# Routed results accumulated in DRAM by an indirect transfer, one zeroed row per token

## The chip, the cores and the metric

The kernel runs on one core of one Trainium2 chip. The metric is device time in microseconds (us) of one execution; the median of the runs is compared. Engines are called as the profile calls them: PE (TensorE), PEld (its weight loads), DVE (VectorE), ACT (ScalarE), POOL (GpSimd) and SP (SyncE, which only issues transfers here). A "q" behind a name is that engine's sequencer.

## The reference

A graph-attention layer with a residual, then a mixture of experts with a residual, for 64 graphs of 128 nodes with 256 features, so 8192 tokens:

```python
x = x + gnn(layernorm(x), adj, W, a)        # attention over 128 nodes, output [out, h]
xf = layernorm(x).reshape(-1, 256)
shared_out = swiglu(xf @ shared_gate_up.T) @ shared_down.T
affinity = sigmoid(xf @ gate_w.T)                          # 16 experts
_, sel = top_k(affinity + expert_bias, 3)                  # 3 experts a token
gating = affinity[sel] / (affinity[sel].sum() + 1e-9)
routed_out = sum_k gating[k] * expert_out[sel[k]]          # swiglu experts, 256 -> 2*256 -> 256
x = x + shared_out + routed_out
```

An expert gets as many tokens as the routing gives it; the inputs make this very uneven.

## The kernel before, in words

**Stage one** handles the tokens in 16 groups of four tiles of 128 tokens (`stages`, a software pipeline in which each engine runs parts of several groups in turn). It computes attention, normalises, transposes, gets the logits, and DVE's `route0` to `route12` choose three experts a token. For each choice the token's row is written to that expert's list in DRAM, `lists`: Pool issues 12 indirect transfers per group (line 497), each of 128 rows. A row holds 256 features, 16 tags (where the result of this choice goes, line 896, from lines 883 and 888) and 16 gate values: 288 floats, 1152 bytes. The buffer `x2` is double; ACT's normalisation (line 636) waits until the scatters of the group two before have landed. Beside it the expert weights are split in a high and a low part and stored in DRAM: SP loads (line 382) and stores (line 388) one expert per step.

**Between the stages** DVE and PE build a `table` (lines 950 to 990, transposes on line 1143): for each of 208 list slots its expert, first row in `lists`, whether weights are to be loaded, and where in the ring they lie. Slots belong to experts in order; a slot is a tile of 128 rows, and rows behind an expert's last are pad rows.

**The list stage** runs over the 208 slots (`each_tile`), unrolled by eight in a hardware loop. Engines run the parts of several slots per step. In step j: SP loads the rows of slot j+3 (line 426) when `take_dest` of slot j-1 is done (`s_dest`) and PE has transposed that slot's rows; PE multiplies slot j by gate and up weights (lines 1172 to 1174, three products each), transposes the hidden tile of j-1 (line 1190), multiplies j-2 by the down weights, and transposes the rows of j+2 (line 1154); ACT scales the result of j-3 by its gate (line 681) into one of four buffers `ysb`, after the scatter of four slots before has landed (`s_ys`) and `take_dest` has given the gate; Pool scatters the result of j-3 (line 522) and runs `take_dest` of j+2 (lines 515 to 517: reads the expert's number from the table, copies destination and gate). SP also loads the weights of later experts when a slot is its expert's first (line 435). The result of choice k of a token goes to row 3*token + k of `routed`; pad rows have a number out of bounds and go nowhere.

**The shared stage** runs over the 64 tiles with the shared expert's weights. SP waits until all scatters have landed, then loads three rows per token (line 465, 384 KB a tile, four buffers `yr`); Pool adds the three (line 533, twice a tile); DVE adds that and the shared expert's result to X1 (lines 1021 and 1024); SP stores (line 468). At the end each engine drains (line 92).

## Time and profile before

| | us |
|---|---|
| median of 3 runs | 1138.9 |
| lowest and highest | 1137.78, 1142.23 |
| span of the profiled execution | 1137.2 |
| PE busy | 928.9 |
| POOL busy | 591.7 |
| stage one and table, about | 0 to 408 |
| list stage, about | 408 to 967 |
| shared stage, about | 967 to 1137 |

The span is that of one profiled execution, from its first to its last instruction. A busy time counts an engine's work, not its sequencer's (waits, register operations, loads of registers, branches), which the rows by line show apart. An engine with idle time can still be late because its sequencer is.

### The profile page before, as it was taken

How to read it: one execution, taken by the hardware profiler on the slowest of the kernel's cores; microseconds unless marked ns; L12 is line 12 of the kernel's file. 1: busy time of each engine (PE TensorE's matmuls, PEld its weight loads, DVE VectorE, ACT ScalarE, POOL GpSimd, SP SyncE). 2: the span in 40 equal slices, each digit the busy share in tenths (PEclk: the TensorE clock that was granted, in tenths of full speed). 3: DMA queues.
4: the chain of work that ended last, by engine and by line, in shares of the span. 5: the costliest groups of instructions: out<-in, count | busy, mean ns of one | idle time of the engine just before them, and what ended most of it. 6: DMA issues, size and time to landing. Idle time of an engine off the chain costs nothing.

```text
span 1137.2 us, 27160 instructions
## 1 busy us (share of the span) xinstructions
PE 928.9 (82%) x5661; PEld 814.5 (72%) x5662; DVE 630.6 (55%) x2159; ACT 578.4 (51%) x1571; POOL 591.7 (52%) x981
## 2 busy tenths in 40 slices
PE   2575675575672269999999999999889999899996
PEld 2475565564562247888888888888768888788885
DVE  3586776776674323444444444444334444688886
ACT  3474464464461134555555555555445556455553
POOL 2227557657656724555545545445435554566654
PEclk9786766766765579999999999999999999999998
DMA  7855655644648375333343433334644331777775
GB/s 252 289 187 188 218 181 183 225 179 177 230 178 288 128 265 200 111 110 108 112 152 120 167 108 108 112 108 156 226 160 144 108 102 38 208 209 203 208 207 149
DMA packets 80562, 193.40 MB, mean 170 GB/s; under 512 B 14094, under 2 KB 51598, under 8 KB 76432
## 3 DMA queue, kind: packets, MB, share of 16 engines
q1 hardware_dynamic: 57872, 129.95, 36.8%
q0 software_dynamic: 21504, 61.90, 14.5%
q10 hardware_dynamic: 1152, 1.18, 0.3%
q8 instruction: 12, 0.20, 0.1%
q14 instruction: 22, 0.18, 0.1%
HBM read 103.43 MB, written 91.64 MB: 172 GB/s over the span
## 4 chain that ended last, share of the span: by engine, by line
PE 62%; DMA 11%; POOL 8%; DVE 8%; issue 6%; ACT 2%; SPq 2%; ACTq 0%; POOLq 0%; DVEq 0%
PE bank L1172 16%; PE bank L1173 15%; PE bank L1174 15%; POOL lists L497 8%; PE bank L1154 5%; PE bank L1190 5%; DMA lists<-ring,pos 5%; DMA ring<-split_w 2%; DMA xs<-lists 2%; PE bank L1128 2%; PE bank L1120 1%; DVE ring L729 1%; PE bank L1110 1%; ACT ring L636 1%; DMA ring<-routed 1%
## 5 line engine op out<-in xcount | busy, mean ns | idle before, releaser
L522 POOL DMA_INDIRECT routed<-ysb,dest x208 | 204.4, 983 | 267.6 <-issue 222.3
L497 POOL DMA_INDIRECT lists<-ring,pos x192 | 192.6, 1003 | 132.1 <-DVE pos L932 76.4
L669 ACT ACTIVATE hTh<-bank 128x256 fp32r<-128x256 f32 x272 | 104.5, 384 | 257.8 <-PE bank L1190 257.8
L1005 DVE TENSOR_TENSOR hTl<-bank,hTh 128x256 fp32r<-128x256 f32 x272 | 115.1, 423 | 209.5 <-ACT hTh L669 209.0
L1172 PE MATMUL bank<-ring,xTh 128*128 x416 | 184.5, 444 | 1.6 <-issue 1.5
L999 DVE TENSOR_TENSOR xTl<-bank,xTh 128x256 fp32r<-128x256 f32 x272 | 114.8, 422 | 113.6 <-ACT xTh L664 111.7
L1173 PE MATMUL bank<-ring,xTl 128*128 x416 | 166.4, 400 | 0.0
L1174 PE MATMUL bank<-ring,xTh 128*128 x416 | 165.1, 397 | 0.0
L664 ACT ACTIVATE xTh<-bank 128x256 fp32r<-128x256 f32 x272 | 104.5, 384 | 96.2 <-PE bank L1154 96.2
L1172 PE MATMUL bank<-ring,hTh 128*128 x416 | 134.5, 323 | 0.0
L533 POOL TENSOR_TENSOR ring<-ring 128x256 f32<-128x256 f32 x128 | 99.2, 776 | 64.1 <-DMA ring<-routed 59.1
L1154 PE MATMUL bank<-cs,xs 128*128 128x128 f32 x544 | 105.1, 275 | 26.6 <-DMA xs<-lists 26.5
L1011 DVE TENSOR_TENSOR hid<-bank,gate 128x256 f32<-128x256 f32 x272 | 113.3, 417 | 19.6 <-ACT gate L674 19.2
L1173 PE MATMUL bank<-ring,hTl 128*128 x416 | 116.8, 281 | 0.0
L1174 PE MATMUL bank<-ring,hTh 128*128 x416 | 116.5, 280 | 0.0
L1190 PE MATMUL bank<-cs,hid 128*128 128x128 f32 x544 | 104.5, 274 | 4.6 <-DVE hid L1011 4.6
L1190 PEld LDWEIGHTS bank<-cs,hid 128*128 128x128 f32 x544 | 76.3, 141 | 42.8 <-DVE hid L1011 5.2
L674 ACT ACTIVATE gate<-bank 128x256 f32<-128x256 f32 x272 | 102.5, 377 | 1.3 <-PE bank L1174 1.3
L1120 PE MATMUL bank<-cs,ring 128*128 128x128 f32 x128 | 25.1, 360 | 93.1 <-ACT ring L636 93.1
L681 ACT ACTIVATE ysb<-bank,gate_j 128x256 f32<-128x256 f32 x208 | 97.8, 470 | 3.8 <-POOL gate_j L517 3.5
L1174 PEld LDWEIGHTS bank<-ring,xTh 128*128 128x128 f32 x416 | 79.0, 190 | 19.6
L1172 PEld LDWEIGHTS bank<-ring,xTh 128*128 128x128 f32 x416 | 79.4, 191 | 12.9 <-issue 3.2
(146 smaller groups left out, 1977.4 us busy)
## 6 DMA issues: line engine op xcount, KB each, us to landing
xs<-lists SPq DMA_DIRECT2D x208, 144.0 KB
split_w<-ring SPq DMA_DIRECT2D x16, 1536.0 KB, 6.1
ring<-split_w SPq DMA_DIRECT2D x16, 1536.0 KB
ring<-routed SPq DMA_DIRECT2D x64, 384.0 KB, 3.9
ring<-in_weights SPq DMA_DIRECT2D x17, 768.0 KB, 8.1
X<-in_x POOLq DMA_DIRECT2D x16, 512.0 KB, 4.8
out<-X SPq DMA_DIRECT2D x64, 128.0 KB, 3.7
routed<-ysb,dest POOLq DMA_INDIRECT x208
```

The costliest lines, as they stand in the source:

```text
L497: nc.gpsimd.indirect_dma_start(out=lists, out_offset=bass.IndirectOffsetOnAxis(ap=pos[p][:, i:i + 1], axis=0), in_=x2[p][:, j, :], in_offs ...
L522: nc.gpsimd.indirect_dma_start(out=routed, out_offset=bass.IndirectOffsetOnAxis(ap=dest[u][:, 0:1], axis=0), in_=ysb[u % 4][:], in_offset= ...
L664: nc.scalar.activation(xTh[:, u % 2].rearrange("p k t -> p (k t)"), p_xT[u % 2][:, 0:D], ACT.Copy).then_inc(s_xh, 1)
L669: nc.scalar.activation(hTh[:, u % 2].rearrange("p k t -> p (k t)"), p_hT[u % 2][:, 0:FF], ACT.Copy).then_inc(s_hh, 1)
L999: nc.vector.tensor_tensor(xTl[:, u % 2].rearrange("p k t -> p (k t)"), p_xT[u % 2][:, 0:D], xTh[:, u % 2].rearrange("p k t -> p (k t)").bi ...
L1005: nc.vector.tensor_tensor(hTl[:, u % 2].rearrange("p k t -> p (k t)"), p_hT[u % 2][:, 0:FF], hTh[:, u % 2].rearrange("p k t -> p (k t)").b ...
L1011: nc.vector.tensor_tensor(hid[:, u % 2], p_gu[u % 2][:, FF:WIDE], gate[:, u % 2], ALU.mult).then_inc(s_hid, 1)
L1154: last = nc.tensor.transpose(p_xT[u % 2][:, k * P:(k + 1) * P], xs[u % 4][:, k * P:(k + 1) * P], ident)
L1172: nc.tensor.matmul(dst, xh, wh, start=first, stop=False)
L1173: nc.tensor.matmul(dst, xl, wh, start=False, stop=False)
L1174: return nc.tensor.matmul(dst, xh, wl, start=False, stop=last_one)
L1190: last = nc.tensor.transpose(p_hT[u % 2][:, k * P:(k + 1) * P], hid[:, u % 2, k * P:(k + 1) * P], ident)
```

## The change

The three results of a token are no longer kept apart. `routed` has one row per token (and 128 spare rows for pad rows); SP zeroes it during stage one (17 transfers), and Pool's scatter adds to the row (`compute_op=ALU.add`). As two experts may add to the same token, the first tile of an expert waits until the scatters of the three slots before have landed; the table gets a fifth value that says which slots are first. For other slots the same instructions wait for a value that is four slots lower. The tag is one number per token, so rows of the lists shrink to 273 floats (1092 bytes). In the shared stage SP loads 128 KB a tile, and Pool adds nothing. The diff, cut at `...`:

```diff
...
 
 REGION = TOKENS + P
 
-TAG, GATE = D, D + E
-ROW = D + 2 * E
+TAG, GATE = D, D + 1
+ROW = D + 1 + E
 LIST_ROWS = E * REGION + P
-NO_ROW = 4 * TOKENS * TOP
 
 
 SLOTS = (TOKENS * TOP + E * (P - 1)) // P
...
 C_ONE = C_PAD + ROW
 C_MOVE = C_ONE + E
 C_ALL = C_MOVE + E
+VALUES = 5
+ZERO_TILES = 4
 
 
 GROUP_SCATTERS = GS * TOP
...
     c[:, C_LOW:C_LOW + P] = p[:, None] < p[None, :]
     c[:, C_IOTA:C_IOTA + E] = np.arange(E)
     c[:, C_BASE:C_BASE + E] = np.arange(E) * REGION
-    c[:, C_TAG:C_TAG + GS] = TOP * (P * np.arange(GS)[None, :] + p[:, None]) - 1
+    c[:, C_TAG:C_TAG + GS] = P * np.arange(GS)[None, :] + p[:, None]
     c[:, C_TILE:C_TILE + 2] = P * np.arange(2)[None, :] + p[:, None]
-    c[:, C_PAD + TAG:C_PAD + GATE] = NO_ROW
+    c[:, C_PAD + TAG] = TOKENS + p
     c[:, C_ONE:C_ONE + E] = 1.0
 
     place = 2 * WX * (np.arange(E + 1) % RING)
...
 
         lists = nc.dram_tensor("lists", [LIST_ROWS, ROW], F32).ap()
         split_w = nc.dram_tensor("split_w", [E, P, 2, WX], F32).ap()
-        routed = nc.dram_tensor("routed", [TOKENS * TOP, D], F32).ap()
-        routed_t = routed.rearrange("(t p k) d -> t p (k d)", p=P, k=TOP)
+        routed = nc.dram_tensor("routed", [TOKENS + P, D], F32).ap()
+        routed_t = routed.rearrange("(t p) d -> t p d", p=P)
 
 
         X1 = sb("X1", [P, TILES, D], F32)
...
         ring = sb("ring", [P, RING, 2, WX], F32R)
         shared = sb("shared", [P, 2, WX], F32R)
 
-        table = sb("table", [1, 4, 2 * P], I32)
+        table = sb("table", [1, VALUES, 2 * P], I32)
         counts_i = sb("counts_i", [1, E], I32)
 
 
...
         topi = sb("topi", [P, GS, 8], U32)
         topf = sb("topf", [P, GS, TOP], F32)
         taken = sb("taken", [P, GS, E], BF16)
-        tag1 = sb("tag1", [P, GS, E], F32)
-        tag2 = sb("tag2", [P, GS, E], F32)
         sel = sb("sel", [P, GS, E], F32)
         den = sb("den", [P, 3, GS], F32)
         before = sb("before", [P, 2, E], BF16)
...
         ended = sb("ended", [P, 2, E], F32)
         tmp2 = sb("tmp2", [P, 2, E], F32)
         ej = sb("ej", [P, 8, 2], F32)
-        tv = sb("tv", [P, 4, 2], F32)
+        tv = sb("tv", [P, VALUES, 2], F32)
         tmp3 = sb("tmp3", [P, 2, E], F32)
 
 
...
         hTl = sb("hTl", [P, 2, KF, P], F32R)
         ysb = [sb(f"ysb_{i}", [P, D], F32) for i in range(4)]
 
-        yr = ring[:, 0].rearrange("p h c -> p (h c)").bitcast(F32).rearrange("p (u c) -> p u c", u=4)
+        yr = ring[:, 0].rearrange("p h c -> p (h c)").bitcast(F32).rearrange("p (u c) -> p u c", u=12)
 
 
         bank = [ctx.enter_context(nc.psum_tensor(f"bank{i}", [P, 512], F32)) for i in range(8)]
...
         s_dest = sem("dest_ready")
         s_ys = [sem(f"result_scattered{i}") for i in range(4)]
         s_yl = [sem(f"routed_loaded{i}") for i in range(4)]
-        s_acc = sem("routed_added")
+        s_zero = sem("routed_cleared")
         s_fin = sem("tile_finished")
         s_store = sem("stored")
 
...
 
             load_weights(0)
 
+            def clear_routed(b, p, r):
+
+                rows = routed[bass.ds((ZERO_TILES * P) * b, ZERO_TILES * P), :].rearrange("(t p) d -> p t d", p=P)
+                zeros = pad[:, 0:D].unsqueeze(1).to_broadcast([P, ZERO_TILES, D])
+                sp.dma_start(rows, zeros).then_inc(s_zero, 16)
+
             def expert_weights(e, p, r):
                 load_weights(later(e, 1))
                 store_weights(e, p, r)
 
-            stages(sp, (3, expert_weights))
+            stages(sp, (3, expert_weights), (0, clear_routed))
+            sp.dma_start(routed[TOKENS:TOKENS + P, :], pad[:, 0:D]).then_inc(s_zero, 16)
 
 
             sp.wait_ge(s_wout[0], 16 * (E // 2))
...
 
                 wait(pool, s_ys[u % 4], 16 * (r - 1))
                 e = pool.value_load(table[0:1, 0, bass.ds(j, 1)], min_val=0, max_val=E - 1)
-                nc.gpsimd.tensor_copy(dest[u][:], xs[u % 4][:, bass.ds(e + TAG, 1)])
+                nc.gpsimd.tensor_copy(dest[u][:], xs[u % 4][:, TAG:TAG + 1])
                 nc.gpsimd.tensor_copy(gate_j[u][:], xs[u % 4][:, bass.ds(e + GATE, 1)]).then_inc(s_dest, 1)
 
-            def scatter_y(j, u):
+            def behind_last_expert(j, u, r):
+
+                if isinstance(j, int) and j < 8:
+                    for d in range(1, min(j, 3) + 1):
+                        pool.wait_ge(s_ys[(u - d) % 4], 16 * ((j - d) // 4 + 1))
+                    return
+                first = pool.value_load(table[0:1, 4, bass.ds(j, 1)], min_val=0, max_val=1)
+                landed = [pool.to_reg(16 * (r + (u % 4 - d) // 4) + 16 * first) for d in range(1, 4)]
+                pool.wait_ge(s_const, 16 * CONSTS)
+                for d in range(1, 4):
+                    pool.wait_ge(s_ys[(u - d) % 4], landed[d - 1])
+
+            def scatter_y(j, u, r):
                 wait_alone(pool, s_y, j + 1)
                 pool.wait_ge(s_dest, j + 1)
+                behind_last_expert(j, u, r)
                 nc.gpsimd.indirect_dma_start(
                     out=routed, out_offset=bass.IndirectOffsetOnAxis(ap=dest[u][:, 0:1], axis=0),
-                    in_=ysb[u % 4][:], in_offset=None, bounds_check=TOKENS * TOP - 1,
-                    oob_is_err=False).then_inc(s_ys[u % 4], 16)
-
-            def add_routed(t, u, r0):
-
-                pool.wait_ge(s_yl[u % 4], 16 * r0 + 16)
-                for k in range(1, TOP):
-                    if k > 1:
-                        pool.wait_ge(s_acc, (TOP - 1) * t + k - 1)
-                    nc.gpsimd.tensor_tensor(yr[:, u % 4, 0:D], yr[:, u % 4, 0:D], yr[:, u % 4, k * D:(k + 1) * D],
-                                            ALU.add).then_inc(s_acc, 1)
+                    in_=ysb[u % 4][:], in_offset=None, compute_op=ALU.add).then_inc(s_ys[u % 4], 16)
 
             pool.wait_ge(s_rows, 1)
+            pool.wait_ge(s_zero, 16 * (GROUPS + 1))
 
             take_dest(0, 0, 0)
             take_dest(1, 1, 0)
 
             def step_b(j, u, r, in_b):
                 if kind(j, in_b, -3) == "list":
-                    scatter_y(j - 3, (u - 3) % 8)
+                    scatter_y(j - 3, (u - 3) % 8, r + (u % 4 - 3) // 4)
                 if kind(j, in_b, 2) == "list":
                     take_dest(j + 2, (u + 2) % 8, r + (u % 4 + 2) // 4)
-                if kind(j, in_b, -3) == "shared":
-                    add_routed(j - 3 - SLOTS, (u - 3) % 8, r + (u % 4 - 3) // 4 - SLOTS // 4)
 
             each_tile(pool, step_b)
 
...
             def route8(a, p, r):
                 dve.wait_ge(s_rt[7], a + 1)
                 nc.vector.tensor_tensor(sel[:], taken[:], aff[:], ALU.mult)
-                nc.vector.tensor_reduce(newly[:], taken[:].rearrange("p j e -> p e j"), AX_X, ALU.add)
-                nc.vector.scalar_tensor_tensor(tag1[:], onehot[:, :, 2], 2.0, taken[:], ALU.mult,
-                                               ALU.add).then_inc(s_rt[8], 1)
+                nc.vector.tensor_reduce(newly[:], taken[:].rearrange("p j e -> p e j"), AX_X,
+                                        ALU.add).then_inc(s_rt[8], 1)
 
             def route9(a, p, r):
                 dve.wait_ge(s_rt[8], a + 1)
-                nc.vector.tensor_tensor(tag2[:], tag1[:], onehot[:, :, 1], ALU.add)
                 with nc.allow_low_precision("whole numbers up to 64"):
                     nc.vector.tensor_tensor(before[:, 1 - p], before[:, p], newly[:], ALU.add)
                 nc.vector.tensor_reduce(den[:, 0], sel[:], AX_X, ALU.add).then_inc(s_rt[9], 1)
...
             def route10(a, p, r):
 
                 dve.wait_ge(s_rt[9], a + 1)
-                nc.vector.tensor_tensor(x2[p][:, :, TAG:GATE], tag2[:],
-                                        tagbase[:].unsqueeze(2).to_broadcast([P, GS, E]), ALU.add)
+                nc.vector.tensor_copy(x2[p][:, :, TAG:GATE], tagbase[:].unsqueeze(2))
                 nc.vector.tensor_scalar(den[:, 1], den[:, 0], 1e-9, None, ALU.add).then_inc(s_rt[10], 1)
 
             def route11(a, p, r):
                 dve.wait_ge(s_rt[10], a + 1)
-                nc.vector.tensor_scalar(tagbase[:], tagbase[:], float(TOP * GS * P), None, ALU.add)
+                nc.vector.tensor_scalar(tagbase[:], tagbase[:], float(GS * P), None, ALU.add)
                 nc.vector.reciprocal(den[:, 2], den[:, 1]).then_inc(s_rt[11], 1)
 
             def route12(a, p, r):
...
             nc.vector.tensor_scalar(ej[:, 6], ej[:, 0], float(E - RING), None, ALU.is_le)
             nc.vector.tensor_scalar(tv[:, 0], ej[:, 0], float(E - 1), None, ALU.min).then_inc(s_tb, 1)
             dve.wait_ge(s_tb, 9)
+            nc.vector.tensor_scalar(ej[:, 7], ej[:, 0], float(E), None, ALU.is_equal)
             nc.vector.scalar_tensor_tensor(ej[:, 5], ej[:, 2], float(P), ej[:, 4], ALU.mult, ALU.add)
             nc.vector.tensor_tensor(tv[:, 2], ej[:, 3], ej[:, 6], ALU.mult).then_inc(s_tb, 1)
             dve.wait_ge(s_tb, 10)
+            nc.vector.tensor_tensor(tv[:, 4], ej[:, 3], ej[:, 7], ALU.max)
             nc.vector.tensor_scalar(tv[:, 1], ej[:, 5], float(E * REGION), None, ALU.min).then_inc(s_tb, 1)
             dve.wait_ge(s_tb, 12)
             nc.vector.tensor_copy(table[:, 0:2].rearrange("p v j -> p (v j)"), bank[6][0:1, :])
-            nc.vector.tensor_copy(table[:, 2:4].rearrange("p v j -> p (v j)"), bank[5][0:1, :]).then_inc(s_rows, 1)
+            nc.vector.tensor_copy(table[:, 2:4].rearrange("p v j -> p (v j)"), bank[5][0:1, :])
+            nc.vector.tensor_copy(table[:, 4], bank[4][0:1, 0:2 * P]).then_inc(s_rows, 1)
 
             def weights_in(j):
 
...
                 nc.vector.tensor_tensor(hid[:, u % 2], p_gu[u % 2][:, FF:WIDE], gate[:, u % 2],
                                         ALU.mult).then_inc(s_hid, 1)
 
-            def finish(j, u):
+            def finish(j, u, r):
 
                 t = j - SLOTS
                 xt = X1[:, bass.ds(t, 1)].squeeze(1)
-                dve.wait_ge(s_acc, (TOP - 1) * (t + 1))
+                dve.wait_ge(s_yl[u % 4], 16 * (r + 1))
 
                 dve.wait_ge(s_xsh, t + 1)
-                nc.vector.tensor_tensor(xt, yr[:, u % 4, 0:D], xt, ALU.add).then_inc(s_fin, 1)
+                nc.vector.tensor_tensor(xt, yr[:, u % 4], xt, ALU.add).then_inc(s_fin, 1)
                 dve.wait_ge(s_fin, 2 * t + 1)
                 dve.wait_ge(s_dn, j + 1)
                 nc.vector.tensor_tensor(xt, p_y[u % 2][:, 0:D], xt, ALU.add).then_inc(s_fin, 1)
...
 
             def step_b(j, u, r, in_b):
                 if kind(j, in_b, -3) == "shared":
-                    finish(j - 3, (u - 3) % 8)
+                    finish(j - 3, (u - 3) % 8, r + (u % 4 - 3) // 4 - SLOTS // 4)
                 if kind(j, in_b, -1):
                     hidden_low(j - 1, (u - 1) % 8)
                 if kind(j, in_b, 0):
...
             pe.wait_ge(s_pos[3], GROUPS)
             nc.tensor.matmul(bank[7][:, 0:E], ones, before[:, GROUPS % 2], start=True, stop=True).then_inc(s_cnt, 1)
             pe.wait_ge(s_tb, 11)
-            for v in range(4):
+            for v in range(VALUES):
                 for h in range(2):
                     at0 = (v % 2) * 2 * P + h * P
                     last = nc.tensor.transpose(bank[6 - v // 2][0:1, at0:at0 + P], tv[:, v, h:h + 1], ident)
```

## Rows read from the trace of the kernel before

**Rows 1.** The page: span and engine totals (busy us, share, instructions).

```profile
span 1137.2 us, 27160 instructions
...
PE 928.9 (82%) x5661; PEld 814.5 (72%) x5662; DVE 630.6 (55%) x2159; ACT 578.4 (51%) x1571; POOL 591.7 (52%) x981
```

**Rows 2.** Busy us by stretch: length, PE, PEld, DVE, ACT, POOL, clock, DMA, GB/s.

```profile
705.00:720.00 15.00, 15.00 (x96) 13.09 (x95) 6.82 (x18) 8.41 (x24) 7.39 (x19) 1.00 0.29 89
440.00:780.00 340.00, 340.00 (x2139) 297.35 (x2138) 158.14 (x402) 190.15 (x535) 172.36 (x402) 1.00 0.36 119
780.00:835.00 55.00, 45.83 (x270) 39.06 (x269) 20.06 (x51) 24.28 (x68) 21.93 (x51) 0.96 0.63 223
...
980.00:1120.00 140.00, 140.00 (x883) 122.48 (x882) 119.74 (x276) 78.14 (x220) 85.12 (x110) 1.00 0.77 206
```

**Rows 3.** Chain of work in stage one: start us, us, what.

```profile
158.18 0.13 DVE tag L883
...
163.01 0.99 POOL lists L497
...
178.08 8.09 DMA lists<-ring,pos
...
205.37 0.99 POOL lists L497
```

**Rows 4.** Pool by line, 440 to 780, then 640.8 to 643.3: ns min/median/max, first to last.

```profile
L521 POOLq EVENT_SEMAPHORE  x134: 42/824/1097, 440.2 to 778.8; - x134
...
L515 POOLq FUSED_REGOPS  x3: 46/51/152, 640.8 to 643.0; - x3
L515 POOLq TENSOR_LOAD <-table x2: 285/286/288, 640.9 to 643.0; - x2
...
L522 POOL DMA_INDIRECT routed<-ysb,dest x2: 981/982/982, 640.8 to 643.1; - x2
...
L522 POOLq MOVE  x1: 29/29/29, 642.3 to 642.3; - x1
...
L104 POOLq EVENT_SEMAPHORE  x1: 43/43/43, 642.9 to 642.9; - x1
...
L109 POOLq ALU_OP  x1: 32/32/32, 641.7 to 641.7; - x1
```

**Rows 5.** Pool's timeline at a stall: start us, us, instruction, idle before it.

```profile
709.20 0.98 POOL L522 DMA_INDIRECT routed<-ysb,dest  x1 [1.25 <-issue]
...
714.42 0.99 POOL L522 DMA_INDIRECT routed<-ysb,dest  x1 [3.93 <-issue]
...
716.06 0.98 POOL L522 DMA_INDIRECT routed<-ysb,dest  x1 [0.34 <-issue]
```

**Rows 6.** Transfers by line: issues, median us from issue to landing.

```profile
lists<-ring,pos POOLq DMA_INDIRECT x192, 2.5
```

**Rows 7.** Chain of work at the border of the stages.

```profile
964.54 2.10 DMA routed<-ysb,dest
966.72 3.36 DMA ring<-routed
...
970.15 0.73 POOL ring L533
```

**Rows 8.** Chain of work at the table.

```profile
389.98 1.88 PE bank L1143 x8
```

**Rows 9.** Transfers issued from 135.0 to 139.5: KB, us to landing.

```profile
split_w<-ring SPq DMA_DIRECT2D x1, 1536.0 KB, 6.6
```

**Rows 10.** Pool's timeline at the start of the list stage: scatters of slots 0 and 7.

```profile
419.90 1.00 POOL L522 DMA_INDIRECT routed<-ysb,dest  x1 [2.26 <-ACT ysb L681]
...
442.14 0.98 POOL L522 DMA_INDIRECT routed<-ysb,dest  x1 [1.38 <-issue]
```

**Rows 11.** The end, line 92.

```profile
L92 POOLq DRAIN  x1: 8932/8932/8932, 1128.0 to 1128.0; - x1
...
L92 SPq DRAIN  x1: 13/13/13, 1131.7 to 1131.7; - x1
```

## Blind prediction of the time after the change

> **What bounds the kernel now.** I read first the span and the engine totals [rows 1], then engine busy time and clock cut at the stage borders [rows 2], then the chain of work inside each stage, and last what Pool's sequencer does between its instructions. In the list stage TensorE is busy 340.0 us of 340 at a granted clock of 1.00; there nothing else can set the pace. One slot takes 2.54 us. Pool looks half idle there (172 of 340 us), but that is its engine; its sequencer is another matter. The shared stage is the same (140.0 of 140). Outside these, 9.2 us are lost at 780 to 835 (small experts, whose weight loads start there), some at the border of the two stages, and some at the end. Stage one (0 to 408 us) is bound by a loop: twelve list scatters on Pool, the landing of the last, normalisation, transposes, logits, routing, scatters again; the chain starts such a round at 163.01 and at 205.37 [rows 3], 42.4 us for two groups.
>
> **Pool in the list stage: free time.** Pool must issue the scatter of a tile when ACT has written it. Its wait for that (line 521) lasts 824 ns in the median and 42 at least [rows 4]: so per slot its sequencer has 0.78 us to spare of 2.54. The same number comes from the other side: after a stall of 5.2 us (709.20 to 714.42) Pool's next step takes 1.64 us [rows 5], and two more 1.70. That stall cost TensorE nothing (15.00 busy of 15.00 [rows 2]), so a lag of 2.7 us is hidden. How much more is hidden I work out from the code: the load of slot j+3 waits for take_dest(j-1), which Pool does in its step j-3; TensorE needs the rows in its step j+1, four steps or 10.2 us later. Less a landing of some 2.5 us (that of a list scatter, also 128 rows [rows 6]) and Pool's own scatter and copies ahead of it (0.98 us [rows 5], and 0.31) this leaves about 6 us of cover.
>
> **What each step gains on Pool's sequencer.** Behind the wait for the tile, so not under it, come a second value_load, three register sums, and waits for a constant and three registers. The value_load of line 515 is 51, 288 and 152 ns [rows 4], and with a check and the gaps between them 0.6 us. A register operation on line 109 is 32 ns, one of line 515 46 [rows 4], each with some 35 ns to the next; three come to 0.24 us (0.08 if packed in one instruction, 0.48 if each takes two). The waits: one instruction of 43 ns on line 104 carries a wait for a register, again with its gap; two are 0.17 (one: 0.09). Taken away are the sum in the index of line 516, an operation of that kind (0.1 us), and the 29 ns move ahead of the scatter (0.06 with its gap). Net: 0.6 + 0.24 + 0.17 - 0.1 - 0.06 = 0.85 us, between 0.6 and 1.1. I round the surplus over 0.78 down to 0.05 us per slot; its ends are -0.18 and +0.32. What is queued behind it: take_dest, on which the row loads of SP and ACT's result wait.
>
> **The waits between experts.** Only the first tile of an expert waits for the landings before it; for others the register names landings four to seven tiles back, for which ACT's result has waited anyhow. Running the reference's own routing on its inputs gives 64, 14, 64, 1, 6, 15, 17 and 14 tiles for the eight experts that get any and one each for the eight that get none: 203 tiles. First tiles are slots 64, 78, 142, 143, 149 to 151, 166 to 170, 187, 188 and 202; the unused slots 203 to 207 wait too, and so do slots 1 to 7 by the constant branch. That is 27. The price: a plain scatter lands 2.10 us after its start [rows 7]. An accumulating one also reads its row first; no row shows it. Below, nothing more (2.1); above, one whole load of rows, 3.36 us [rows 7], on top: 5.5. I take 2.9, near to the two scatter rows (2.10 and 2.5 [rows 6, 7]). From the move to the scatter's start is 0.8 us (642.3 to 643.1 [rows 4]), so landing comes 3.7 us after it, and the next scatter is due after 2.6: 1.1 us exposed, between 0.3 and 3.7. The Trainium skill (DMA: Bandwidth & Descriptors, Latency and other measured facts) puts an access to HBM at 0.2 us on average and 2 us at high load. By it, as an estimate, the landing would be 2.3 to 4.1 us and the exposed part up to 2.3; the sum here goes by the rows above.
>
> **The sum, from the span of 1137.2 (median 1138.9, so 1.7 more).**
> Stage one: line 883 (0.13 us [rows 3]) and the like line 888 leave DVE's part of the chain and line 896 shrinks, 0.3 us in each of 8 rounds, -2.4. The table gets two more transposes (a quarter of 1.88 us [rows 8]) and one more copy, +0.8. The zero stores of 512 KB sit between the store of split weights and the next load on SP's queue. That store of 1536 KB takes 6.6 us to land beside a list scatter's 8.1 [rows 3, 9], so 512 KB more could delay that landing by 2.2 us in each of 8 rounds (+18); or, being in packets of 1 KB that alternate with Pool's, let it through sooner (-8). I take +1. Rows of the lists are 5% shorter: 0. Together -0.6.
> Start: slots 1 to 7 pass at 0.8 + 2.9 + 0.1 = 3.8 us each, slot 7 at 419.9 + 26.6 = 446.5 and not 442.1 [rows 10]: 4.4 us of lag.
> Slots 8 to 141: 134 x 0.05 = 6.7, two waits 2.2, and the stall of Pool that is absorbed today, 2.7; with the lag 16.0, less 6 of cover: +10.
> Slots 142 to 202: the 9.2 us that TensorE waits anyhow [rows 2] give the cover back; then 51 x 0.05 and eight waits of 1.1, 11.4 less 6: +5.4.
> Border: the shared stage may begin only when the last scatter has landed (the chain goes through it [rows 7]), so nothing covers it: five waits 5.5, the longer step 0.85, the slower landing 0.8, the 6 us of lag that cover held: +13.2. Gained: Pool's two additions, 0.73 each [rows 7], 1.5, and a load of 128 KB and not 384, 3.36 down to some 2.3: -2.6. Net +10.6.
> Shared stage: 128 additions leave Pool, and 256 KB per tile leave the queues, but TensorE is full there: 0. They are cover for nothing.
> End: Pool's drain starts at 1128.0, lasts 8.9 us and ends 5.3 us after SP's at 1131.7 [rows 11]. With Pool idle for the whole shared stage I expect it long done: -5.3 (0 if it is a fixed cost of the end), and -0.5, as DVE need not wait for Pool's last addition.
> 1138.9 - 0.6 + 10 + 5.4 + 10.6 - 5.8 = 1158.5, say **1158**.
>
> **The rivals.**
> (1) *Pool's step stays under its slack* (net 0.6 to 0.75). Then waits are caught up between experts and only the border is left: five waits 1.5 to 5.5, 0.6 and 0.8 of longer step and landing, less 2.6: about +2; with -0.6 and -5.8 this is 1135; with a lag of the cluster 166 to 170 carried over, up to 1141. For it: register operations seem packed (one 42 to 50 ns instruction holds several). Against: the load alone takes four fifths of the slack.
> (2) *Faster*: the same, with zero stores that let list scatters through, -8: 1127 to 1133. For it: every removed item is real, and the end drain alone is 0.5%.
> (3) *The landing decides*: an accumulating scatter at 5.5 us exposes 3.7 us at every wait, 2.6 more than in the sum; 15 of the 27 lie outside stretches where TensorE waits anyhow: +39, 1200. It decides from about 3.5 us of landing. The Trainium skill (DMA: Bandwidth & Descriptors, Rules for kernel authors) demands this wait: an accumulate beside another access of the same bytes loses one; so it can't be had cheaper by dropping it. No run here shows that.
> (4) *Stage one is hit* by the zero stores: +18, 1175.
> (5) *The change doesn't do what it says*: if accumulation made Pool's descriptor work longer than 2.2 us per scatter (0.98 now), the engine itself would be the bound, and every slot would pay.
>
> **How the numbers follow.** Likeliest, Pool's sequencer just over its slack: 0.45. (3), (4), (5) or a surplus near its upper end, all slower: 0.2. (1): 0.22, mostly within 0.5%. (2): 0.13. Half a per cent is 5.7 us, about what a measurement of this kernel can tell from none. Slower 0.65, same 0.2, faster 0.15. The range goes from (2) at 1131 to 1200, where a surplus of 0.25 us per slot (185 x 0.2 above mine, +37) ends; its own range for the likeliest case is 1146 to 1180.
>
> **What would show it.** Right: in the list stage line 521's wait falls to its floor of 42 ns, Pool's scatters start over 2.56 us apart, TensorE drops below full; the waits on s_ys last about 1 us at first tiles; Pool's drain is done early. Wrong: line 521 still waits 0.1 us or more and TensorE stays full (rival 1); waits on s_ys over 2 us (rival 3); a round of stage one longer than 42.4 us (rival 4).

## The result, and the profile after

| us | before | after |
|---|---|---|
| median | 1139.0 | 1195.4 |
| lowest and highest | 1137.8, 1142.2 | 1190.7, 1197.3 |
| span of the profiled execution | 1137.2 | 1194.4 |

The ratio is 1.0469, 95% interval 1.0442 to 1.0495: 56 us slower, where 19 were forecast. The summary page of the kernel after, to be read against [rows 1]; the last line is a group of instructions with its count, busy us, mean ns of one, and idle us before them:

```profile
span 1194.4 us, 27949 instructions
...
PE 945.8 (79%) x5663; PEld 823.5 (69%) x5664; DVE 611.2 (51%) x2130; ACT 580.2 (49%) x1571; POOL 614.8 (51%) x853
...
L541 POOL DMA_INDIRECT routed<-ysb,dest x208 | 325.2, 1564 | 214.5 <-issue 116.9
```

Pool has 128 additions less to do and is busier all the same: its scatter takes 1564 ns instead of 0.98 us [rows 5].

**Where it went, by place.** I took the start of TensorE's transposition of each of the 272 tiles from both traces (line 1154 before, 1162 after) and subtracted. Tiles 0 to 207 are the slots of the list stage, the others the shared stage's, of which TensorE can begin six before the border holds it.

| stretch | after minus before at its end, us | gained or lost in it | forecast |
|---|---|---|---|
| stage one, to tile 0 | +5.0 | +5.0 | -0.6 |
| tiles 0 to 140 | +26.3 | +21.3 | +10 |
| tiles 140 to 213 | +48.5 | +22.2 | +5.4 |
| border, tiles 213 to 214 | +63.0 | +14.5 | +10.6 |
| shared stage, to tile 271 | +63.0 | 0.0 | 0 |
| the end (spans: 1194.4 - 1137.2) | +57.2 | -5.8 | -5.8 |

Engine busy time of the kernel after in the stretch of the list stage that [rows 2] also has, same columns:

```profile
440.00:780.00 340.00, 325.94 (x1999) 282.44 (x1998) 147.06 (x374) 178.96 (x500) 236.87 (x378) 0.98 0.63 111
```

TensorE was full for 340.0 of 340 us; now 14 are missing from the same stretch, and the DMA engines are busy 0.63 of the time instead of 0.36, for slightly fewer bytes (111 GB/s for 119).

**One such loss, step by step.** Pool's timeline (start us, us, instruction, idle before it) around slot 78, the first tile of the third expert:

```profile
641.61 1.56 POOL L541 DMA_INDIRECT routed<-ysb,dest  x1 [1.16 <-issue]
...
646.09 1.56 POOL L541 DMA_INDIRECT routed<-ysb,dest  x1 [2.60 <-DMA routed<-ysb,dest]
...
648.46 1.56 POOL L541 DMA_INDIRECT routed<-ysb,dest  x1 [0.49 <-issue]
```

and the chain of work behind TensorE there (start us, us, what):

```profile
641.61 3.74 DMA routed<-ysb,dest
...
647.25 0.61 POOL dest L522
...
650.29 0.35 SPq L441
650.78 0.33 SPq L427
651.43 8.34 DMA xs<-lists
659.82 0.33 PE bank L1162
```

The scatter of slot 77 starts at 641.61 and lands 3.74 us later. That of slot 78 starts at 646.09, a step of 4.48 us where the next is 2.37: the wait exposes 2.0 us or so (Pool's wait on line 535 lasts 1.96 us at slot 64 and 1.99 here). Then take_dest runs (line 522); SP, which waits for it, issues the load of the next expert's weights (line 441, 1536 KB) and half a microsecond later the rows of a coming tile (line 427). These rows land after 8.34 us instead of 2.5, and TensorE stands. Before, the same weight load stood ahead of the same rows, but Pool had been on time, so that its cover (some 6 us by the prediction, some 8 by b_seq below) lay under it. The same chain around slot 64 has `609.48 8.57 DMA xs<-lists`. A stand also costs more than its length: behind that one, from 618 to 622 us, the granted clock is 0.50, the lower of the two levels, and TensorE's products take 0.43 us each instead of 0.23. Tile 74 starts 6.9 us late by it, tile 75 another 2.4.

The border, chain of work (start us, us, what), against [rows 7]:

```profile
1019.56 3.70 DMA routed<-ysb,dest
...
1024.01 3.80 DMA routed<-ysb,dest
...
1028.55 3.63 DMA routed<-ysb,dest
1032.26 2.12 DMA ring<-routed
```

Each unused slot waits for the landing of the one before, one after another, 4.5 us from one scatter to the next. The end, against [rows 11] (ns min/median/max, first to last):

```profile
L93 POOLq DRAIN  x1: 6592/6592/6592, 1029.6 to 1029.6; - x1
```

Pool's drain is over at 1036.2 and no longer ends the kernel.

### The profile page after: what moved, and what is told of

Read it like the earlier page. It is cut to its first block, busy times and chain, and to the rows that moved or that the text cites. A ratio compares the mean times of both kernels' runs of the same rounds, so it can differ in the third digit from the quotient of the medians.

```text
span 1194.4 us, 27949 instructions
## 1 busy us (share of the span) xinstructions
PE 945.8 (79%) x5663; PEld 823.5 (69%) x5664; DVE 611.2 (51%) x2130; ACT 580.2 (49%) x1571; POOL 614.8 (51%) x853
## 3 DMA queue, kind: packets, MB, share of 16 engines
q10 hardware_dynamic: 1152, 1.12, 0.4%
## 4 chain that ended last, share of the span: by engine, by line
PE 41%; DMA 22%; issue 12%; POOL 8%; DVE 7%; POOLq 5%; ACT 2%; SPq 2%; ACTq 0%; DVEq 0%
PE bank L1180 10%; PE bank L1182 10%; PE bank L1181 10%; DMA routed<-ysb,dest 7%; POOL lists L503 6%; DMA lists<-ring,pos 5%; DMA X<-in_x 4%; DMA xs<-lists 3%; PE bank L1162 3%; PE bank L1198 3%; PE bank L1136 3%; DMA ring<-split_w 2%; POOLq L531 2%; POOLq L521 2%; PE bank L1128 1%
## 5 line engine op out<-in xcount | busy, mean ns | idle before, releaser
L541 POOL DMA_INDIRECT routed<-ysb,dest x208 | 325.2, 1564 | 214.5 <-issue 116.9
L1013 DVE TENSOR_TENSOR hTl<-bank,hTh 128x256 fp32r<-128x256 f32 x272 | 115.5, 425 | 243.3 <-ACT hTh L677 243.2
L1180 PE MATMUL bank<-ring,xTh 128*128 x416 | 187.2, 450 | 5.3 <-issue 4.8
L1182 PE MATMUL bank<-ring,xTh 128*128 x416 | 167.8, 403 | 0.0
L522 POOL CAST dest<-xs 128x1 int32<-128x1 f32 x208 | 154.5, 743 | 20.4 <-issue 15.0
L523 POOL COPY gate_j<-xs 128x1 f32 x208 | 152.6, 734 | 0.0
L1180 PE MATMUL bank<-ring,hTh 128*128 x416 | 136.0, 327 | 0.0
L1182 PE MATMUL bank<-ring,hTh 128*128 x416 | 118.1, 284 | 0.0
L1162 PEld LDWEIGHTS bank<-cs,xs 128*128 128x128 f32 x544 | 66.4, 142 | 58.1 <-DMA xs<-lists 57.9
```

The costliest lines, as they stand in the source:

```text
L522: nc.gpsimd.tensor_copy(dest[u][:], xs[u % 4][:, TAG:TAG + 1])
L523: nc.gpsimd.tensor_copy(gate_j[u][:], xs[u % 4][:, bass.ds(e + GATE, 1)]).then_inc(s_dest, 1)
L541: nc.gpsimd.indirect_dma_start(out=routed, out_offset=bass.IndirectOffsetOnAxis(ap=dest[u][:, 0:1], axis=0), in_=ysb[u % 4][:], in_offset= ...
L1013: nc.vector.tensor_tensor(hTl[:, u % 2].rearrange("p k t -> p (k t)"), p_hT[u % 2][:, 0:FF], hTh[:, u % 2].rearrange("p k t -> p (k t)").b ...
L1162: last = nc.tensor.transpose(p_xT[u % 2][:, k * P:(k + 1) * P], xs[u % 4][:, k * P:(k + 1) * P], ident)
L1180: nc.tensor.matmul(dst, xh, wh, start=first, stop=False)
```

## The experiments

All "tile" numbers below are starts of transpositions minus those of the kernel before, from one profiled execution each. This table gathers them; "list stage" is tile 213 less tile 0. Tile 0 carries a difference that is no version's: the first list scatter starts between 77.3 and 83.0 us (before 78.3, after 81.8, b_seq 81.5, though b_seq changes nothing ahead of it). Where stage one matters I give the time from that scatter to tile 0: 330.3 us before, 331.8 after.

| version | ratio [95%] | tile 0 | tile 140 | tile 213 | tile 214 | list stage |
|---|---|---|---|---|---|---|
| after | 1.0469 [1.0442, 1.0495] | +5.0 | +26.3 | +48.5 | +63.0 | +43.5 |
| b_seq | 1.0273 [1.0224, 1.0321] | +3.7 | +26.0 | +35.2 | +36.0 | +31.5 |
| b_acc | 0.9953 [0.9927, 0.9979] | -8.4 | -7.0 | -3.6 | -2.9 | +4.8 |
| b_clear | 0.9906 [0.9879, 0.9934] | -8.6 | -6.8 | -8.4 | -7.4 | +0.2 |
| a_plain | 1.0186 [1.0139, 1.0234] | +4.9 | +15.2 | +24.7 | +31.2 | +19.8 |
| a_planes | 1.0175 [1.0131, 1.0219] | +14.2 | +19.6 | +26.1 | +26.5 | +11.9 |
| a_light | 1.0235 [1.0198, 1.0273] | +3.6 | +13.4 | +23.7 | +37.1 | +20.1 |
| a_row288 | 1.0412 [1.0359, 1.0466] | -0.9 | +18.4 | +42.1 | +56.4 | +43.0 |
| a_if | 1.0398 [1.0364, 1.0431] | +0.5 | +18.6 | +39.0 | +53.4 | +38.5 |
| a_tail | 1.0332 [1.0292, 1.0373] | +3.9 | +23.8 | +45.9 | +45.8 | +42.0 |
| c_all | 1.0133 [1.0094, 1.0172] | -1.8 | +9.9 | +25.3 | +24.8 | +27.1 |
| c_swap | 1.0088 [1.0061, 1.0114] | -2.7 | +6.9 | +21.7 | +22.7 | +24.4 |
| c_best | 1.0021 [1.0001, 1.0041] | -8.0 | -1.1 | +13.2 | +14.0 | +21.2 |

### The sequencer's share alone: b_seq

The kernel before, with the load, the register sums and the register waits ahead of each scatter; the fifth value is always 0.

```diff
+                first = pool.value_load(table[0:1, 4, bass.ds(j, 1)], min_val=0, max_val=1)
+                landed = [pool.to_reg(16 * (r + (u % 4 - d) // 4) + 16 * first) for d in range(1, 4)]
+                pool.wait_ge(s_const, 16 * CONSTS)
+                for d in range(1, 4):
+                    pool.wait_ge(s_ys[(u - d) % 4], landed[d - 1])
```

> The kernel before, plus only the sequencer work of the change on Pool: the load of a fifth table value (always 0 here), three register sums and the waits, all for landings that are long past. Plain scatters, three rows a token. Theory W (the waits between experts and the landing of the accumulating scatter, 3.8 us, cost the time; the added register work alone just fits in the 2.54 us of a slot, as the 2.51 us mean of Pool's steps after the change suggests): at most +8 us, 1139 to 1147, with TensorE nearly full in the list stage. Rival S (Pool's register work is what costs): +25 us or more.

It took 1173.3 us. A step of Pool takes 2.71 us, the mean of eight; the kernel after makes the like in 2.51, as it drops the sum of line 516 and the move of the bounds. So 2.54 is the edge, and 0.2 us per slot decide. At 0.17 over it, Pool's scatters fell from 1.4 us behind their place at slot 12 to 8.1 us at slot 41 (2.7 of them in one stall of Pool), where their place is the distance from TensorE's transposition of the same tile in the kernel before. TensorE lost 0.3 us in that time: the cover is some 8 us, a little more than the 6 that I had worked out. From there TensorE paid 0.17 us a slot (+6.6 at tile 40, +10.6 at tile 64). Then the weight load behind slot 64 cost 7.4 us at once (+11.1 at tile 70, +18.5 at tile 75), though nothing here waits for a landing: such a load hurts as soon as the cover is spent, whatever has spent it.

The larger of the two answers holds, but for this version. In the kernel after, the step of 2.51 is under the edge, but by 0.03 us: a lag of 2 us would take 67 slots to make up.

### Accumulation and zero stores alone: b_acc and b_clear

b_acc is the kernel before with three zeroed rows per token, and an adding scatter without waits; b_clear has the zero stores alone.

```diff
+            def clear_routed(b, p, r):
+                rows = routed[bass.ds((12 * P) * b, 12 * P), :].rearrange("(t p) d -> p t d", p=P)
+                zeros = pad[:, 0:D].unsqueeze(1).to_broadcast([P, 12, D])
+                sp.dma_start(rows, zeros).then_inc(s_zero, 16)
...
-                    oob_is_err=False).then_inc(s_ys[u % 4], 16)
+                    oob_is_err=False, compute_op=ALU.add).then_inc(s_ys[u % 4], 16)
```

> The kernel before, with its scatters accumulating into three zeroed rows a token (so 1536 KB of zero stores per group in stage one, three times those of the change), no waits between experts, no added register work. Theory W: in the list stage the 3.8 us landings and the 1.56 us scatters on Pool are hidden, under +5 us from slot 0 to the border, apart from some us at weight loads; stage one is longer by what three times the zero stores cost. Rival A (the accumulating transfers themselves, with one packet of 1 KB per row, cost the time): +20 us or more in the list stage.

> The kernel before with the zero stores of 1536 KB per group and nothing else of the change: plain scatters, no waits between experts, Pool's sums kept. Theory (the stores' packets of 1 KB let Pool's list scatters land earlier, and that is what made the version with zeros and accumulation 0.5% shorter): stage one 8 us shorter than before, rounds of 40.3 us instead of 42.3, and the whole 8 to 11 us shorter, 1130 us, since the 5 us that accumulation cost at weight loads fall away. Rival (the gain came from somewhere else, such as the run's own start): stage one within 2 us of before, total 1140.

Accumulation without waits costs 4.8 us in the whole list stage, though the scatter takes 1.56 us of Pool and the DMA share is 0.68: TensorE stays at 339.5 of 340. Both expectations of the list stage hold (under +5, and the 5 us gone in b_clear). Stage one, which the zero stores were to lengthen, came out shorter. And more stores made the kernel faster: b_clear is at 1130.7 us, 0.94% under the kernel before, as its theory said, and is the fastest of all. Its chain of work in stage one (start us, us, what):

```profile
161.93 13.79 DMA ring<-in_weights
...
196.34 6.81 DMA lists<-ring,pos
```

This list scatter at a group's end lands after 6.81 us instead of 8.09 [rows 3], and from 150 to 245 us the chain is for 57% the stream of weights and no longer the loop through the lists. Two groups follow each other in 40.0 us (first scatters at 243.2 and 283.2) instead of 42.4. The rival, a lucky start, is out: both versions begin their first scatters later than the kernel before (81.8 and 82.5 us for 78.3), and from there to tile 0 take 318.2 and 317.7 us instead of 330.3. So the gain is in stage one, but the theory's reason for it is not borne out. List scatters issued from 130 to 400 us (count, median us to landing), before and in b_acc, whose stage one is that of b_clear:

```profile
lists<-ring,pos POOLq DMA_INDIRECT x160, 2.5
...
lists<-ring,pos POOLq DMA_INDIRECT x164, 6.2
```

The stores do not let the scatters through sooner; in the median they land later. What does shorten the stage stays open, and no run varied the size of the packets alone.

### The changed kernel without adding: a_plain

```diff
-                    in_=ysb[u % 4][:], in_offset=None, compute_op=ALU.add).then_inc(s_ys[u % 4], 16)
+                    in_=ysb[u % 4][:], in_offset=None).then_inc(s_ys[u % 4], 16)
```

> The changed kernel with plain instead of accumulating scatters (so the last expert's result stays in a token's row, not the sum of three); all waits and register work kept. Theory W: a wait between experts costs 0.3 to 0.7 us instead of 2.0, landings under weight loads are shorter; 1155 to 1170. Rival S: 1190 or more, since Pool's sequencer does the same work.

1163.6 us, as its first theory said: the waits stay, and a landing of some 2.4 us instead of 3.7 gives back 24 of the 43.5 us of the list stage. Accumulation costs 5 us by itself and 24 under these waits: what is dear is their product.

### Without real waits: a_planes

Four zeroed tensors in turn, no wait for a landing that isn't long past, and one tensor of the four read in the end, so that three parts of the sum are left out.

```diff
-                landed = [pool.to_reg(16 * (r + (u % 4 - d) // 4) + 16 * first) for d in range(1, 4)]
+                landed = [pool.to_reg(16 * (r + (u % 4 - d) // 4) + 0 * first) for d in range(1, 4)]
...
-                    out=routed, out_offset=bass.IndirectOffsetOnAxis(ap=dest[u][:, 0:1], axis=0),
+                    out=planes[u % 4], out_offset=bass.IndirectOffsetOnAxis(ap=dest[u][:, 0:1], axis=0),
```

> The changed kernel with the wait between experts made needless: slot j adds into one of four zeroed tensors, j mod 4, so two adds to one row are always four slots apart and already ordered by the reuse of ysb. The register work stays (its result is for landings long past), the constant branch of slots 1 to 7 is gone; the shared stage reads one of the four tensors only (the other three parts of the sum are left out); zero stores are four times as many. Theory W2 (register work alone fits since two small operations left Pool's step; waits, and landings of 3.8 us and more with no cover left, cost the time): from slot 0 to 213 at most 10 us over the kernel before, instead of 43.5, and a border of 5 to 8 us instead of 19. Rival A (accumulating transfers cost it): 25 us or more in the list stage.

The list stage loses 11.9 us instead of 43.5 and the border 0.4 instead of 14.5. That is a little over the 10 us of the theory, and far from the rival. But not all of these 31.6 us are the waits'. The register work was not kept whole: with the factor 0 a part of the sums is gone, eight slots have 45 fused register operations on Pool's sequencer and not 53, and the step falls to 2.41 us at best instead of 2.51. a_if, below, has the waits and a step of 2.42, and loses 38.5; so the fair price of the waits in the list stage is some 26.6 us. Four times the zero stores put tile 0 at +14.2, 9 us behind the changed kernel's, which is why the total of 1162.1 us looks less good.

### The weight loads: a_light

```diff
-                    sp.dma_start(ring[:, bass.ds((e + RING - 1) % RING, 1)].squeeze(1).bitcast(F32),
-                                 split_w[bass.ds(e + RING - 1, 1)].squeeze(0)).then_inc(s_w, 16)
+                    sp.dma_start(ring[:, bass.ds((e + RING - 1) % RING, 1)].squeeze(1)[:, :, 0:64].bitcast(F32),
+                                 split_w[bass.ds(e + RING - 1, 1)].squeeze(0)[:, :, 0:64]).then_inc(s_w, 16)
```

> The changed kernel with the weight loads of the list stage cut from 1536 KB to 64 KB each (only the first 64 columns of each of the two halves are loaded, so the results of later experts are not the reference's). Theory (the jumps after slots 64 and 78 come from the waits meeting a weight load once the cover is spent: row loads and accumulating scatters land in 5 to 9 us then): the slot times keep the start's +5 us and then grow by the bare waits alone, +8 to +12 us at slot 140 instead of +26, and less than +25 at slot 213 before the border; total 1160 to 1172. Rival (the waits and the longer step alone make the jumps, whatever the queue carries): slot 140 at +20 or more, total 1190.

1170.2 us and +23.7 at tile 213, as the theory said; +13.4 at tile 140 is a little over its +8 to +12. The loads are all but gone, and the list stage loses 20.1 us instead of 43.5. Some of this the kernel before would gain too (TensorE waits 9.2 us at 780 to 835 there [rows 2]), so the clean figure is that of tiles 0 to 140: 9.8 instead of 21.3. Landings of the adding scatter, 440 to 780 us, in the kernel after and then in a_light:

```profile
DMA to landing us min/median/max: 3.5/3.8/8.8
```

```profile
DMA to landing us min/median/max: 3.5/3.8/4.3
```

The median is the same; the tail of 8.8 us is the weight load's.

### Stage one and rows of 1092 bytes: a_row288

```diff
-TAG, GATE = D, D + 1
-ROW = D + 1 + E
+TAG, GATE = D, D + E
+ROW = D + 2 * E
```

> The changed kernel with rows of 288 floats in the lists (1152 bytes, as before) instead of 273 (1092 bytes); the tag stands in 16 columns again. Theory U (rows that start off a 64-byte boundary write slowly; list scatters at 396 to 410 us land after 5 to 7 us, before it was 2.5 to 3.3): the list stage starts 3 us sooner, 1191 to 1193. Rival: no difference, 1195.

1189.0 us, 2 us under what the theory gave. The medians differ by 6.4 us, though the two intervals overlap. The stage itself is clearer: from the first list scatter to tile 0 it takes 325.9 us instead of 331.8, and the other versions bear this out (c_all and c_swap, with rows of 1152 bytes, 325.7 and 325.9; a_if, a_tail, a_light and a_plain, with 1092, from 330.5 to 332.5). Landings of the list scatters issued from 384 to 404 us, first with rows of 1092 bytes (after), then of 1152:

```profile
DMA to landing us min/median/max: 2.5/5.3/7.7
```

```profile
DMA to landing us min/median/max: 2.5/3.0/3.9
```

The Trainium skill (DMA: Bandwidth & Descriptors, How a descriptor splits into AXI transactions) has a transfer cut at every multiple of 256 bytes of its address. By it, as an estimate, a row of 1092 bytes takes 5.25 in the mean and one of 1152 takes 5: the sign agrees, but 5% is not 5.3 us for 3.0, nor the 4.0 for 2.9 that the scatters issued from 160 to 340 us take. What else slows the shorter rows stays open.

### Cheaper registers, fewer waits: a_if and a_tail

a_if branches over the waits; a_tail lets only true first tiles wait (not slots 1 to 7, nor the unused ones) and sends pad rows out of bounds.

```diff
-                landed = [pool.to_reg(16 * (r + (u % 4 - d) // 4) + 16 * first) for d in range(1, 4)]
-                pool.wait_ge(s_const, 16 * CONSTS)
-                for d in range(1, 4):
-                    pool.wait_ge(s_ys[(u - d) % 4], landed[d - 1])
+                with pool.If(first == 1):
+                    for d in range(1, 4):
+                        pool.wait_ge(s_ys[(u - d) % 4], 16 * (r + (u % 4 - d) // 4) + 16)
...
-            nc.vector.tensor_tensor(tv[:, 4], ej[:, 3], ej[:, 7], ALU.max)
+            nc.vector.tensor_tensor(tv[:, 4], ej[:, 3], ej[:, 7], ALU.is_gt)
```

> The changed kernel with the register sums and waits of ordinary slots put behind a branch: the table value is loaded, and only where it is 1 are the three waits made. Pool's ordinary step shortens by 0.3 us or so, from a mean of 2.51 to 2.2, so that the lag after a wait is made up within some ten slots. Theory W2 (what makes the waits and the weight loads visible is that Pool never makes up its lag): 15 to 25 us faster than the change, 1170 to 1180. Rival (the waits themselves can't be hidden): 1185 to 1195.

> The changed kernel with waits only at true first tiles: slots 1 to 7 and the five unused slots don't wait; pad rows are out of bounds and go nowhere (one more register move per slot). Theory W2: start -5, border -8 (four or five times 2.0), 1180 to 1184. Rival (the border is set by the lag that is left, not by the unused slots' waits): -3 or less there.

a_if, 1187.5 us, stays above what its theory allowed and in its rival's range. The branch made a step 2.42 us instead of 2.51, a third of the gain I had expected, and the list stage got back 5.0 us: this much more speed on the sequencer doesn't hide the waits. a_tail, 1179.7 us, took the whole border away (tiles 213 to 214: -0.1 us instead of +14.5), so those 14.5 are the unused slots' waits, where the theory had 8; the waits of slots 1 to 7 were worth 1.5 us at most in the list stage (42.0 for 43.5), where it had 5.

### Everything together: c_all, c_swap and c_best

c_all has rows of 288 floats, the branch, and waits at true first tiles only. c_swap also puts take_dest ahead of the scatter, c_best also triples the zero stores.

```diff
+                if kind(j, in_b, 2) == "list":
+                    take_dest(j + 2, (u + 2) % 8, r + (u % 4 + 2) // 4)
                 if kind(j, in_b, -3) == "list":
                     scatter_y(j - 3, (u - 3) % 8, r + (u % 4 - 3) // 4)
-                if kind(j, in_b, 2) == "list":
-                    take_dest(j + 2, (u + 2) % 8, r + (u % 4 + 2) // 4)
...
-ZERO_TILES = 4
+ZERO_TILES = 12
```

> A candidate: waits behind a branch, waits only at true first tiles, pad rows out of bounds, and rows of 288 floats. If each part is worth what the runs so far say (288 floats -6, branch -15 to -25, start and tail -13): 1145 to 1160; with the lag gone also the weight loads are covered, then 1135 to 1145.

> The version with all repairs so far (rows of 288 floats, waits behind a branch and at true first tiles only, unused slots out of bounds) with one more edit: Pool takes the row number and gate of tile j+2 before, not after, the scatter of tile j-3. Theory (what a landing wait costs TensorE is the work queued behind it on Pool: the row loads wait for these copies): with the copies ahead of the wait the row loads no longer lag, only the result buffers do; the list stage loses 10 to 15 us instead of 27 and the total is 1142 to 1150. Rival (the result buffers are what binds, or the copies now wait for a late row load and hold the scatter up): 1155 to 1165.

> The version before this one (copies ahead of the scatter) with zero stores of three times the rows (1536 KB per group instead of 512, two thirds of it to rows that nothing reads). Theory: stage one gets the 8 us of the longer zero stores without costing the list stage anything: 6 to 9 us under the version with the swap alone, 1134 to 1143. Rival (with the swap, or with the change's one store per group, stage one has that gain already): within 2 us of it.

c_all: 1156.8 us, in the range for the parts added up and not in the one for a lag that is gone, and all that is left is in the list stage, in steps at slots 64, 78, 142 and so on, where a real wait meets a weight load. The swap was worth some 4 us by the medians (1152.6), with intervals that overlap, so neither text holds: it lies between the two, the list stage still loses 24.4. What TensorE waits for from 420 to 1000 us shows why (us in total, times, longest), in c_all and then in c_swap:

```profile
PE bank L1170 <- DMA xs<-lists: 23.7, 11, 4.8
...
PE bank L1206 <- DVE hid L1027: 4.0, 1, 4.0
```

```profile
PE bank L1206 <- DVE hid L1027: 25.7, 15, 4.7
...
PE bank L1170 <- DMA xs<-lists: 5.5, 3, 3.5
```

The waits for rows are all but gone, and waits for the hidden tile stand in their place. Behind these is ACT, which stands before writing `ysb` until a scatter has landed (40.0 us in 30 waits for 20.7 in 14) and makes the hidden tiles late: the result buffers bind now, as the rival said. The zero stores gave 7.0 us more (1145.6), as expected of the step if not of the total; 5.3 of them are there at tile 0 (-2.7 to -8.0). So the design, mended everywhere and with zero stores that it does not need, reaches 1.0021 [1.0001, 1.0041]: the kernel before again, and 1.3% behind b_clear on the same chip. A version of b_clear that also moves the shared stage's additions off Pool, to have the end's 5.8 us as well, wasn't tried.

## Why the prediction was right and wrong

*The forecast's outline held, its sum did not.* Slower, with Pool's sequencer and the waits as the cause, and inside the range; but by 56 us, three times what was forecast and outside the 1146 to 1180 of its likeliest case. Two steps failed: the landing of an adding scatter, and the cover, which was spent once and under which a weight load was put at nothing.

*What a slot gains on the sequencer*: near in size, wrong in sign against the slack. 0.85 us net was taken; 2.51 us per step less the 1.76 that the slack leaves (2.54 - 0.78) makes 0.75. The surplus is -0.03 and not +0.05, so the sign that scatters would start over 2.56 us apart failed, while line 539, the wait for the tile, is at its floor as forecast (median 43 ns). A net of 0.75 is the condition of rival 1, whose 1135 did not come: it had the waits caught up between experts, and 0.03 us a slot is no speed to catch up with.

*The waits between experts*: the first step that failed, by size. I took a landing of 2.9 us, "near to the two scatter rows", and 1.1 exposed; measured are 3.7 and 2.0, so the working from landing to exposed time holds. The rows that I leaned on were plain scatters, which land in 2.4 us here (b_seq). The nearest row in form was not the nearest in work; but a whole load of rows on top, my upper bound of 5.5, was too much as well. The Trainium skill's latency of an access to HBM (DMA: Bandwidth & Descriptors, Latency and other measured facts), cited in the prediction, gave an estimate of 2.3 to 4.1 us, and the measured 3.7 agrees with its upper half. My own sum named the edge: rival 3 "decides from about 3.5 us of landing". It was the true case, with its sign (line 535's waits, from 2 to 5.9 us) seen. That the time came out near its 1200 is luck: by its own working, 0.9 us more at 15 waits is 13.5 us, so 1172.

*The cover*: the second step that failed, and the dearer one. Its size was about right (6 us, where b_seq shows some 8), but I spent it as a constant, once per stretch. It is what hides a weight load of 1536 KB, and a first tile brings a wait and, often, such a load some four microseconds behind it (646.09 and 650.29 in the rows above). With the cover gone, a load costs TensorE 4 to 10 us that it had cost nothing. The sum has no term for this; a_light prices it at 11.5 us up to tile 140 (21.3 - 9.8), about the 11.3 by which that stretch missed its +10; the smaller misses there, of the step and the waits, go opposite ways.

*Tiles 140 to 213*: +22.2 for +5.4, the same error where thirteen first tiles stand close together. In a_planes, without the waits and with the shorter step, it is 6.5 (26.1 - 19.6).

*Stage one*: -0.6 forecast, +5.0 measured. But 3.5 of these are the start's (81.8 for 78.3 us at the first list scatter); without them it is +1.5. "Rows are 5% shorter: 0" was wrong: they cost 5.9 us (a_row288). The zero stores were put between +18 and -8 and taken as +1; a round of stage one got 0.6 us shorter (208.1 - 166.3 = 41.8 for 42.4), which nearly pays for the rows, and with three times the stores the lower bound of -8 is passed (-12.1, b_clear). Rival 4 did not show in the kernel after; with four times the stores (a_planes) the stage took 345.6 us and not 331.8, so its direction is real too.

*Border*: +14.5 for +10.6; the waits are as named, with 3.7 us per landing.

*Shared stage and end*: 0.0 and -5.8, as forecast.

## What to carry to other kernels

A wait that is rare is priced by what stands next to it, not by its length: here a tile that waits for a landing comes some four microseconds ahead of a 1536 KB load, and the spare time that used to hide that load is the same time that the wait spends. An engine whose step is 0.03 us under the pace has no power to catch up, so count each delay as kept until a stretch where everybody waits. And where an operation does more than the one in the trace (adds, not only writes), price it at one row and at the sum of both (2.1 and 5.5 us here, 3.7 measured) and ask which verdict each gives.

## What the runs showed of the chip that I had not expected

- An adding scatter of 128 rows of 1 KB holds Pool for 1.56 us (plain: 0.98), lands in 3.7 us (plain: 2.4), and raises the DMA engines' busy share in the list stage from 0.36 to 0.63; yet without waits it costs 4.8 us in 208 slots (b_acc).
- More stores on a busy stretch made it shorter: 16 stores of 1536 KB of zeros took 12.1 us off stage one, from its first scatter to tile 0 (b_clear). It has a limit: with 2048 KB a group in four stores (a_planes) the stage was some 14 us longer than in the kernel after, with 512.
- Rows loaded right behind a weight load of 1536 KB landed after 8.3 and 8.6 us in the two places shown, instead of 2.5.
- Rows of the lists that are 60 bytes shorter land more slowly: 5.3 us in the median for 3.0 at the end of stage one, 4.0 for 2.9 in its middle.
- Where stage one begins in earnest moves by 5 us between executions of kernels that are alike up to there; one trace against one trace can't tell less than that at its start.
